# The last stage of a graph and mixture-of-experts kernel: a lag of two batches, a ring of four, every other residual add on GpSimd

## The diff under test

The ring of banks and of `final` buffers goes from 8 to 4. VectorE works on batch b - 2, not b - 3, when it takes the moments of batch b. The residual of odd batches is added by GpSimd, behind the power and the product of batch b; even batches stay on VectorE. The one semaphore of finished batches becomes two, one for even and one for odd batches. The range of the loop over batches becomes -3 to 17, in place of 0 to 18; below 0 an iteration holds no instruction.

```diff
--- before.py
+++ after.py
@@ -48,7 +48,7 @@
 
     EARLY = (K * (B - S) * N - E * (P - 1)) // P // (2 * SLOTS) * (2 * SLOTS)
     SKIP = 1 << 20
-    RING = 8
+    RING = 4
     LOADS = 8
 
     dispatched = nc.dram_tensor("dispatched", [E * REGION + P, ROW], FP32, kind="Internal").ap()
@@ -163,8 +163,7 @@
         y_room += [payload[q][:, :, :, :].rearrange("p c k r -> p (c k r)")[:, i * N:(i + 1) * N] for q in range(2) for i in range(2)]
         Y_RING = len(y_room) // 2
         y0, y1 = y_room[0::2], y_room[1::2]
-        final = [r[:, :].rearrange("p (c d) -> p c d", c=C) for r in [adj_raw[1][:, i, :] for i in range(4)] + [r_sb, z_sb, n_sb, t_sb]]
-        assert len(final) == RING
+        final = [adj_raw[1][:, q, :].rearrange("p (c d) -> p c d", c=C) for q in range(RING)]
         norm3 = [sb(f"norm3{q}", [P, C, 2]) for q in range(RING)]
 
         weight_raw = [r_sb[:, l * D:(l + 1) * D] for l in range(4)] + [z_sb[:, 0:D]]
@@ -227,7 +226,7 @@
         loaded_y = [sem(f"loaded_y{q}") for q in range(Y_RING)]
         y_ready, y_stats, y_aggr, norm3_ready, rstd3_ready = (sem(n) for n in ("y_ready", "y_stats", "y_aggr", "norm3_ready", "rstd3_ready"))
         x_beta_ready, yn_ready, scaled_ready = (sem(n) for n in ("x_beta_ready", "yn_ready", "scaled_ready"))
-        final_ready = sem("final_ready")
+        final_ready = [sem(f"final_ready{odd}") for odd in range(2)]
         final_stored = [sem(f"final_stored{q}") for q in range(RING)]
 
         def post_index(g, s):
@@ -322,7 +321,7 @@
 
         def batches(eng, unit):
 
-            for b in range(B + 3):
+            for b in range(-3, B + 2):
                 unit(b)
 
         def place_biases(eng, parts, at, width):
@@ -410,7 +409,7 @@
                     sp.dma_start(dst.rearrange("p (c d) -> p c d", c=C), result_rows[k][:, b * C:(b + 1) * C, :]).then_inc(loaded_y[q], 16)
 
             def store(b):
-                sp.wait_ge(final_ready, b + 1)
+                sp.wait_ge(final_ready[b % 2], b // 2 + 1)
                 sp.dma_start(out_rows[:, b * C:(b + 1) * C, :], final[b % RING]).then_inc(final_stored[b % RING], 16)
 
             for b in range(Y_RING):
@@ -553,6 +552,11 @@
             def norms(b):
                 if 0 <= b < B:
                     rstd_of(b, norm3_ready, norm3[b % RING], power3_ready, rstd3_ready)
+                if 0 <= b - 2 < B and b % 2:
+                    q = (b - 2) % RING
+                    pool.wait_ge(scaled_ready, b - 1)
+                    pool.wait_ge(x_beta_ready, b - 1)
+                    pool.tensor_tensor(final[q], final[q], x1[:, (b - 2) * C:(b - 1) * C, :], ALU.add).then_inc(final_ready[1], 1)
 
             batches(pool, norms)
 
@@ -1238,10 +1242,10 @@
 
 
             def finish(b):
-                now, before = 0 <= b < B, 0 <= b - 3 < B
-                q, r = b % RING, (b - 3) % RING
+                now, before = 0 <= b < B, 0 <= b - 2 < B
+                q, r = b % RING, (b - 2) % RING
                 if before:
-                    v.wait_ge(yn_ready, b - 2)
+                    v.wait_ge(yn_ready, b - 1)
                     v.tensor_tensor(final[r], final[r], gamma_sb[:, None, :].to_broadcast([P, C, D]), ALU.mult).then_inc(scaled_ready, 1)
                 if now:
                     v.wait_ge(y_ready, b + 1)
@@ -1253,9 +1257,10 @@
                         last = v.bn_aggr(norm3[q][:, c, :], stat2[:, c, :])
                     last.then_inc(y_aggr, 1)
                 if before:
-                    v.wait_ge(scaled_ready, b - 2)
-                    v.wait_ge(x_beta_ready, b - 2)
-                    v.tensor_tensor(final[r], final[r], x1[:, (b - 3) * C:(b - 2) * C, :], ALU.add).then_inc(final_ready, 1)
+                    if b % 2 == 0:
+                        v.wait_ge(scaled_ready, b - 1)
+                        v.wait_ge(x_beta_ready, b - 1)
+                        v.tensor_tensor(final[r], final[r], x1[:, (b - 2) * C:(b - 1) * C, :], ALU.add).then_inc(final_ready[0], 1)
                 if now:
                     v.wait_ge(y_aggr, b + 1)
                     v.tensor_scalar(norm3[q][:, :, 0], norm3[q][:, :, 0], -1.0, None, ALU.mult)
```

## The program it belongs to

```python
def reference(x, adj, nodemask, ...):
    x = x + gnn(layernorm(x), adj, nodemask, ...)   # 5 layers of aggregation and GRU
    x = x + ffn(layernorm(x), ...)                  # mixture of experts
    return x                                        # 16 x 512 x 128, float32

def ffn(x, gate_w, gate_b, w1, b1, w2, b2, gamma, beta):
    ...                                             # top 2 of 16 experts by token
    moe = jnp.sum(topk_w[..., None] * sel, axis=2)
    y = x + moe
    mu = jnp.mean(y, axis=-1, keepdims=True)
    var = jnp.var(y, axis=-1, keepdims=True)
    return (y - mu) / jnp.sqrt(var + EPS) * gamma + beta
```

## Where the time went without the edit

| | |
|---|---|
| median of 3 executions | 867.14 us (867.05 to 867.9) |
| profiled execution, its time | 867.14 us |
| its span in the profile | 865.0 us |
| busy, whole span | PE 803.0, VectorE 727.7, ScalarE 522.4, GpSimd 484.8 us |
| from 830 to 840 us | PE 9.04, VectorE 9.86, ScalarE 5.88, GpSimd 6.16 us of 10; granted clock 1.00 |
| DMA from 830 to 840 us | share 1.05, 302 GB/s |
| first load of the last stage issued | 810.61 us |
| last store issued | 862.31 us |

### Profiler output for the unedited kernel

One profiled execution on the slowest core, in us unless ns is written; L12 is line 12 of the kernel. 1 busy time (PEld: TensorE's weight loads), 2 busy tenths in 40 slices (PEclk: granted clock), 3 DMA queues, 4 the chain that ended last, 5 costly groups with the idle time before them and its releaser, 6 DMA issues.

```text
span 865.0 us, 15862 instructions
## 1 busy us (share of the span) xinstructions
PE 803.0 (93%) x4610; PEld 670.1 (77%) x4610; DVE 727.7 (84%) x2309; ACT 522.4 (60%) x1032; POOL 484.8 (56%) x491
## 2 busy tenths in 40 slices
PE   6999999999999999999999999958998999999391
PEld 4777788787888888788788778738997999999130
DVE  5789989989989998998998998985975888887298
ACT  5676776685785776676677667535353554444064
POOL 3365428426535734833832852671777777777364
PEclk9999999999999999999999999978999999999697
DMA  9424101300300300210210100012343333331494
GB/s 298 137 74 170 50 1 38 110 1 32 116 1 25 97 27 13 82 54 7 78 64 1 38 14 1 29 37 70 91 114 107 104 104 104 97 89 58 137 298 148
DMA packets 77213, 67.39 MB, mean 78 GB/s; under 512 B 8833, under 2 KB 63021, under 8 KB 77132
## 3 DMA queue, kind: packets, MB, share of 16 engines
q1 hardware_dynamic: 68272, 49.39, 19.9%
q0 software_dynamic: 8704, 16.93, 5.5%
q10 hardware_dynamic: 156, 0.07, 0.0%
HBM read 44.07 MB, written 23.28 MB: 78 GB/s over the span
## 4 chain that ended last, share of the span: by engine, by line
PE 78%; DVE 10%; SPq 4%; DMA 2%; POOL 2%; issue 2%; ACT 1%; POOLq 0%; ACTq 0%; DVEq 0%
PE bank L563 10%; PE bank L565 10%; PE bank L564 10%; PE bank L593 8%; PE bank L590 8%; PE bank L782 4%; PE bank L610 4%; PE bank L746 3%; PE bank L734 2%; PE bank L665 2%; PE bank L666 2%; PE bank L652 2%; SPq L348 2%; PE bank L737 2%; PE bank L754 2%
## 5 line engine op out<-in xcount | busy, mean ns | idle before, releaser
L463 POOL TENSOR_TENSOR halves<-h,halves 128x512 fp32r<-128x512 f32 x80 | 103.5, 1294 | 194.2 <-ACT halves L804 193.2
L478 POOL DMA_INDIRECT dispatched<-payload,slots x128 | 131.3, 1026 | 34.2 <-issue 34.2
L856 ACT ACTIVATE r_sb<-bank,bias_rz 128x512 f32<-128x512 f32 x80 | 54.8, 685 | 112.3 <-PE bank L565 112.3
L912 ACT ACTIVATE adj_raw<-bank 128x512 f32<-128x512 f32 x72 | 43.0, 598 | 106.1 <-PE bank L737 103.3
L804 ACT ACTIVATE halves<-bank 128x256 fp32r<-128x256 f32 (+1 forms) x188 | 93.0, 515 | 7.4 <-PE bank L754 7.0
L563 PE MATMUL bank<-halves,w_hh_hi 128*128 128x512 f32 x240 | 95.2, 397 | 1.4 <-POOL halves L463 1.4
L565 PE MATMUL bank<-halves,w_hh_hi 128*128 128x512 f32 x240 | 95.0, 396 | 0.0
L564 PE MATMUL bank<-halves,w_hh_lo 128*128 128x512 f32 x240 | 94.8, 395 | 0.0
L456 POOL TENSOR_TENSOR norm<-norm,exponent 128x4 f32<-128x4 f32 x48 | 63.9, 1330 | 52.3 <-DVE norm L962 28.3
L590 PE MATMUL bank<-edges_all,halves 128*128 128x512 f32 x320 | 89.6, 402 | 0.0
L872 ACT ACTIVATE n_sb<-t_sb,cols 128x256 f32<-128x256 f32 x160 | 72.7, 502 | 25.2 <-DVE t_sb L1148 24.7
(11 more groups left out here) (228 smaller groups left out, 2326.8 us busy)
## 6 DMA issues: line engine op xcount, KB each, us to landing
adj_raw<-in_adj SPq DMA_DIRECT2D x16, 1024.0 KB, 5.2
adj_raw<-dispatched SPq DMA_DIRECT2D x120, 65.0 KB
payload<-in_L_ffn_w SPq DMA_DIRECT2D x8, 512.0 KB, 4.0
edges_all<-result SPq DMA_DIRECT2D x16, 256.0 KB, 3.9
dispatched<-payload,slots POOLq DMA_INDIRECT x128
adj_raw<-result SPq DMA_DIRECT2D x8, 256.0 KB, 4.0
payload<-result SPq DMA_DIRECT2D x8, 256.0 KB, 4.5
out_x<-adj_raw SPq DMA_DIRECT2D x8, 256.0 KB, 2.3
```

The costliest lines, as they stand in the source:

```text
L463: pool.tensor_tensor(h_lo[s], h[s][:, :], h_hi[s].bitcast(FP32), ALU.subtract).then_inc(h_lo_ready, 1)
L478: pool.indirect_dma_start(out=dispatched[:, :], out_offset=bass.IndirectOffsetOnAxis(ap=slots[s][:, n:n + 1], axis=0), in_=payload[s][:, n ...
```

## Timing with the edit

Run time went up by 0.79%.

The changed kernel takes 872.53 us (median of 7 executions, 871.17 to 874.76), the kernel before 866.6 us on the same chips (median of 7). The ratio is 1.0079, with a 95% interval from 1.0064 to 1.0093: slower by about 0.8%, or 6.8 us (866.6 x 0.0079). The two medians alone lie 5.9 us apart.

A forecast was written before the change was run, and what follows sets the result against it. The prediction took a chain over VectorE, GpSimd and ScalarE to bound the last stage at 5.94 us per two iterations, not 5.08. With the drain, the last add ends 6.0 us later: 873.0 us, range 869.5 to 877.0.

The forecast's parts named there:

- The chain's length: Last stage, gamma multiply to the normalisation its iteration feeds: two iterations cost at least 5.94 us, not 5.08.
- the start of iteration 14: Last stage: iteration 2 starts near 823.15 us, iteration 14 six pairs of 5.94 us later, at 858.8.
- The prediction's way to a gain: Last stage: normalisation returns about 0.9 us sooner, shorter odd iterations show, drain trimmed: 864.5 us; faster given 0.06.
- The add taken off VectorE: Last stage: the 0.69 us add leaving VectorE shortens only odd iterations, which then stand idle before the next even one.
- The drain: After iteration 15's start: moments end near 863.3 us, then normalisation 3.0, gamma 0.7, GpSimd add 1.3, ending near 868.3.
- what an iteration saves without its add: Odd iterations on VectorE, last stage: shorter by the whole add, 0.69 us.
- the add's price on GpSimd: Odd batches' residual add on GpSimd, last stage: about 1.3 us, fitting into the gap.
- The ring of four does not bind: Banks and result buffers, last stage: rings of four should not bind, PE and stores having some microseconds in hand.
- The sum: Last stage: last add ends near 868.3 us against 862.28 before, 6.0 us later, same store behind; forecast 873.0 us.

## Afterwards

### Why the time came out as predicted, and where the steps were off

**The main cause.** VectorE worked three batches behind the one whose moments (mean and variance) it takes, and now works two behind (the lag). This puts a chain over three engines on the path: moments on VectorE, power on GpSimd, normalisation on ScalarE, then gamma on VectorE. In the changed kernel VectorE waits 1.23 us for ScalarE in every second iteration, and two iterations (a pair) take 5.95 us against 5.07 before. From its first normalisation to the end, the last stage takes 50.5 us against 43.4. With 0.69 us taken out of the chain, by leaving out half of the normalisation, the pair fell to 5.36 us and the kernel to 1.0025 times the time before, from 1.0079. With the lag alone cut, everything else as before, the kernel took 871.3 us (ratio 1.0051) and the stage 47.6 us: 4.2 of the 7.1 us.

**The chain's length.** The prediction read a chain of 5.94 us from the timeline before and let it set the pair. Right: 5.95 us. It put the start of iteration 14 at 37.2 us behind the first normalisation's start (858.8 - 821.61), and it came at 856.16 - 818.89 = 37.3 us. The price came from steady rows in which the power already ran behind a gamma multiply (1.38 us), and it was good to 0.01 us. It would not have held for the lag alone: there the power started 0.06 us ahead of the gamma multiply, took 1.01 us in place of 1.39, and the pair took 5.56 us. The prediction's way to a gain was that power and normalisation come back some 0.9 us sooner because the engines collide less. The power of odd batches did fall to 1.01 us; that of even batches, which sets the pace, stayed at 1.39. Even 5.56 us, with every power at 1.01, is no gain over 5.07.

**The add taken off VectorE.** The prediction had it buy nothing, since VectorE stands idle after its shorter iteration. It bought nothing, but it also cost, and that the prediction did not see. With the lag cut and the odd adds moved, at a ring of eight, the stage took 50.4 us, against 47.6 with the lag alone. Nearly all of it is the power: with the adds on VectorE both iterations wait a little and the power gets ahead of the gamma multiply. With the odd adds gone, the odd gamma multiply starts 0.17 us before the power, and the chain is 0.39 us longer in each of seven pairs, 2.7 us. At the old lag, where nothing waits for that chain, the adds on GpSimd alone made the kernel slower too: 869.2 us, ratio 1.0036. There both engines' adds start together, and a VectorE operation of 0.16 us is held for 1.23 us. Without that hold, a pair would be 5.69 - (1.23 - 0.16) = 4.6 us, an estimate from that trace and not a run. So putting the lag back in the changed kernel did not win either (870.6 us, ratio 1.0036), against what I had expected of it.

**The drain.** This is where two terms were mis-sized. The first is what an iteration saves without its add: the prediction took off the add's full 0.69 us, so that the last odd iteration's moments would end about 1.9 us behind its gamma multiply. They ended 2.17 us behind it (846.80 to 848.97 in the steady part), only 0.46 us sooner than in an even iteration. The second is the add's price on GpSimd, about 1.3 us: it is 1.26 us by itself, but 1.73 us when it starts behind a gamma multiply. In the steady part this fits into the gap, as predicted. At the end it does not: GpSimd's add of 1.73 us holds VectorE's next add, which takes 1.64 us in place of 0.69, and the last gamma multiply starts 0.6 us after its data was ready (864.39 against 862.27 + 1.50). The last add ended 47.5 us behind the first normalisation's start (865.15 + 1.26 - 818.89), where the prediction's sum had 46.7.

**The ring of four does not bind.** Right: alone it took 865.4 us (ratio 0.9991, interval 0.9977 to 1.0005), and a ring of eight in the changed kernel left it at 873.1 us. PE does wait 8.4 us for ScalarE. After waits of 2.25 us its granted clock fell to 0.50, the 1.2 GHz level, from 846 to 848 us, and was 0.94 on average from 820 to 850 us, where it had 1.00 before. With the ring of eight it stayed at 1.00 over that stretch, and the pair was 5.95 us all the same; so neither reaches the path.

**The sum.** The forecast was 873.0 us, the median is 872.5. Part of that closeness is luck: the stage grew by 7.1 us in the profiled execution, where 6.0 were forecast, and the span by 4.4 us only, as this stage began 2.7 us earlier. Where it begins differs by 3.9 us among the eight profiles, and executions of one kernel scatter by some 4 us.

### What to carry to other kernels

Before a software pipeline's lag is cut, add up the chain from the last instruction of the iteration that produces to the first that consumes, over all engines, and hold it against the iterations that are left in between: here 5.94 us against 5.07. Work that is moved off an engine which then waits for another's result buys nothing, and it can shift who starts first: here it put the power behind a multiply and lengthened the chain by 0.39 us. And an add moved from VectorE to GpSimd has to be placed where VectorE doesn't need the same path to memory, or it can cost VectorE more (1.07 us) than it takes off it (0.46 us).

### What the runs showed of the hardware

The adds and multiplies of 128x512 on VectorE and on GpSimd, of two tensors in the tile memory each, did not overlap in their work: the second ended a steady time behind the first. GpSimd's add ended 1.12 us behind VectorE's gamma multiply (846.07 against 844.95) and 1.13 us behind VectorE's add (844.66 against 843.53, with the lag put back). VectorE's add ended 0.55 us behind GpSimd's (864.47 against 863.92). GpSimd's add of 128x512 takes 1.26 us alone, 1.73 us from a start 0.08 us behind VectorE's multiply of 0.69, and 1.82 us when the adds start within 0.04 us of each other. A VectorE operation on 128x4 then waits until it ends, 1.23 us in place of 0.16. The power on GpSimd takes 1.01 us alone and 1.39 us when it starts 0.17 us behind a gamma multiply. VectorE's statistics, which read a PSUM bank, ran beside GpSimd's add with neither longer (0.88 and 1.26 us, the run with half of the normalisation, at 839.84 and 840.00).

The other way round, the power holds almost nothing. With the lag alone cut it started at 847.31 and the gamma multiply 0.06 us later; they ran side by side, 1.01 and 0.69 us, neither longer. With 0.03 us between the starts, at 825.05 and 825.08, the multiply took 0.72 us.

The Trainium skill, page "SBUF — State Buffer", section "SBUF: two separate sides", says that VectorE and GpSimd share a pair of ports under an exclusive lock, which a VectorE operation with two SBUF inputs (against a GpSimd operation that reads SBUF) or in a two-port mode takes against a GpSimd operation for the whole of the instruction. For the 128x512 operations the traces agree: 1.82 - 1.26 = 0.56 us is the time for which VectorE's add kept GpSimd out, and the small operation behind it was then kept out for 1.07 us. For the power they don't: VectorE's multiply, with two SBUF inputs, ran beside it. It also says that whichever starts first gets the pair; here GpSimd's recorded start is 0.03 us the earlier one (842.84 against 842.87) and VectorE went first, so starts this close together do not tell who holds it.

The page "GPSIMD Engine Reference" of the Trainium skill, section "4.1 Engine selection", gives about twice VectorE's time for operations with two inputs. The trace has 1.26 against 0.69 us, 1.8 times, without a collision.
